# Graph attention: the projections' input made from x already turned, normalised by GpSimd with a packed table of row factors

## The edit

x is handed over a second time as the input `in_xT`, transposed by the host to (batch, feature, row). The mean and deviation are still taken from the rows; rstd and -mean*rstd of batch b + 2 are made while batch b is projected, kept side by side in `rows`, stored to HBM as 16 numbers (64 bytes) a partition, and loaded back for batch b + 1, the whole table on every partition (1 MB written). GpSimd multiplies and adds the table's entries to `xT` in place, 16 operations of 128x512 a batch. ScalarE takes relu of `xT` as the high part, VectorE the low part, both from SBUF. Batch 0 still goes the old way, with TensorE's transposes; `turned_hi` and `turned_lo` stay for it. In batch 0 the two normalisations of batches 1 and 2 are made, the second beside the value tiles, and the masks and their loads are placed otherwise (`MASK_BESIDE`, `ADJ_BESIDE`). `xs` is loaded in quarters, `v_out` holds two parts of two tiles instead of eight tiles, and `q_hh`, `q_ll` and `k_hl` become one tensor for each slot, of which the second ones belong to the attention stage.

```diff
+        xT = sb("xT", [P, C, sh.N], F32)
+        row_bc = sb("row_bc", [P, 2 * sh.N], F32)
+        rows = sb("rows", [P, 2, T], F32)
 @block.sync
+            def load_x(b, n):
+                ts = slice(n * T // X_QUARTERS, (n + 1) * T // X_QUARTERS)
+                sp.dma_start(xs[:, ts, :], x[b, ts.start * P:ts.stop * P].rearrange("(t p) n -> p t n", p=P)).then_inc(x_loaded, 16)
+            def load_turned(b, c):
+                ...
+                    sp.wait_ge(hT_lo_made, b * T + T)
+                sp.dma_start(xT[:, c, :], x_turned[b + 1, c * P:(c + 1) * P]).then_inc(xT_loaded, 16)
+            def store_rows(b):
+                sp.wait_ge(ln_steps, (b - 1) * LN_OPS + LN_OPS)
+                sp.dma_start(stat_d[b], rows[:, :, :].rearrange("p i t -> p (i t)")).then_inc(stat_stored, 16)
+            def load_rows(b):
+                sp.wait_ge(stat_stored, b * 16 + 16)
+                after(sp, x_shifted, b * H_OPS)
+                sp.dma_start(row_bc[:, :], stat_d[b + 1].rearrange("(a p) n -> a (p n)", a=1).partition_broadcast(P)).then_inc(rows_loaded, 16)
             def step(b, left):
+                if left and not masks_beside(b):
+                    for c in range(C):
+                        load_turned(b, c)
+                    load_rows(b)
                 for j in range(J):
+                    ...  # batch 0: load_turned(0, j - 1) at j = 1..4, store_rows(1) at 2, load_rows(0) at 3
+                        if left >= 3 and j >= J - X_QUARTERS:
+                            sp.wait_ge(ln_steps, (b + 1) * LN_OPS + T)
+                            load_x(b + 3, j - (J - X_QUARTERS))
+                        if left >= 2 and j == LN_AT + 1:
+                            store_rows(b + 2)
 @block.gpsimd
+            def normalise(b):
+                pool.wait_ge(xT_loaded, b * (16 * C) + 16 * C)
+                wait_apart(pool, rows_loaded, b * 16 + 16, pool_passed)
+                table = row_bc[:, :].rearrange("q (p i t) -> q i t p", p=P, i=2)
+                for h, cols in halves():
+                    ts = slice(h * T // 2, (h + 1) * T // 2)
+                    for i, op, made in ((0, ALU.mult, x_scaled), (1, ALU.add, x_shifted)):
+                        if i == 1:
+                            wait_apart(pool, x_scaled, b * H_OPS + (h + 1) * C, pool_passed)
+                        for c in range(C):
+                            part = xT[:, c, cols].rearrange("q (t p) -> q t p", p=P)
+                            nc.gpsimd.tensor_tensor(part, part, table[:, i, ts, :], op).then_inc(made, 1)
 @block.scalar
+            def next_hi(b, t):
+                act.wait_ge(v_ready, b * T + (t + 1))
+                act.wait_ge(x_shifted, b * H_OPS + C * (t // (T // 2) + 1))
+                cols = slice(t * P, (t + 1) * P)
+                nc.scalar.activation(hT_hi[:, :, cols], xT[:, :, cols], ACT.Relu).then_inc(hT_hi_made, 1)
-                    if left and j > LN_AT:
-                        relu_ln(b + 1, range(T)[3 * (j - LN_AT - 1):3 * (j - LN_AT)])
 @block.vector
+            def next_lo(b, t):
+                dve.wait_ge(hT_hi_made, b * T + T + (t + 1))
+                cols = slice(t * P, (t + 1) * P)
+                nc.vector.scalar_tensor_tensor(out=hT_lo[:, :, cols], in0=xT[:, :, cols], scalar=0.0,
+                                               in1=hT_hi[:, :, cols].bitcast(F32), op0=ALU.max,
+                                               op1=ALU.subtract).then_inc(hT_lo_made, 1)
-                    if left:
-                        turned_lo(b + 1, t)
+                    if masks_beside(b):
+                        if t < T // 2:
+                            row_stats(2, (2 * t, 2 * t + 1))
+                        if t == T // 2 - 1:
+                            layer_norm(2)
+                        if t >= T // 2:
+                            next_lo(b, t - T // 2)
+                        if t in MASK_BESIDE_V:
+                            make_masks(MASK_BESIDE_V[t])
+                    elif left:
+                        next_lo(b, t)
+                if masks_beside(b):
+                    for t in range(T // 2, T):
+                        next_lo(b, t)
 @block.tensor
                     mm.then_inc(v_ready, 1)
-                    if left:
-                        turn(b + 1, t)
```

More of the change, by code:

```diff
@@ L77, in load_qk @@
     if n < 4:
-        sp.dma_start((q_hh, q_ll)[low][tops[h], slot].bitcast(F32),
+        sp.dma_start((q_hh, q_ll)[low][slot][tops[h]].bitcast(F32),
                      qk_d[b, pair, (QHI, QLO)[low], :, half * BANK:(half + 1) * BANK]
@@ L81, in load_qk, with project_stage @@
     else:
-        sp.dma_start(k_hl[tops[h], slot, :, low * BANK:(low + 1) * BANK].bitcast(F32),
+        sp.dma_start(k_hl[slot][tops[h], :, low * BANK:(low + 1) * BANK].bitcast(F32),
                      qk_d[b, pair, (KHI, KLO)[low], :, h * BANK:(h + 1) * BANK]
                      .rearrange("(h p) n -> p h n", h=2)).then_inc(qk_loaded[slot], 16)
-def project_stage(nc, sh, ctx_outer, io, scratch, keep, early):
+def project_stage(nc, sh, ctx_outer, io, scratch, x_turned, keep, early):
     x, adj, Wq, bq, Wk, bk, Wv, bv, Wo, bo = io
-    qk_d, v_d = scratch
+    qk_d, v_d, stat_d = scratch
     mask, Wo_hi, Wo_lo, bo_bc, ident = keep
@@ L93, in project_stage @@
     J = 2 * PAIRS
+    V_PARTS = 4
+    VT = T // V_PARTS
     with ExitStack() as ctx:
@@ L108, in project_stage @@
         lo_out = sb("lo_out", [P, 2, sh.N], F32R)
-        v_out = sb("v_out", [P, PAIRS, T, P], F32)
+        xT = sb("xT", [P, C, sh.N], F32)
+        row_bc = sb("row_bc", [P, 2 * sh.N], F32)
+        v_out = sb("v_out", [P, 2, PAIRS, VT, P], F32)
         bv_bc = sb("bv_bc", [P, sh.D], F32)
@@ L119, in project_stage @@
         t3 = sb("t3", [P, T], F32)
-        rstd = sb("rstd", [P, T], F32)
-        nmr = sb("nmr", [P, T], F32)
+        rows = sb("rows", [P, 2, T], F32)
         tp = ctx.enter_context(nc.psum_tensor("tp", [P, 2, BANK], F32))
@@ L151, in project_stage @@
         qk_stored = [sem(f"qk_stored{i}") for i in range(2)]
-        v_stored = sem("v_stored")
-        v_flat = v_out[:, :, :, :].rearrange("p a t n -> p (a t n)").rearrange("p (w c n) -> p w c n", w=2, c=C)
+        v_stored = [sem(f"v_stored{i}") for i in range(2)]
+        xT_loaded = sem("xT_loaded")
+        stat_stored = sem("stat_stored")
+        rows_loaded = sem("rows_loaded")
+        x_scaled = sem("x_scaled")
+        x_shifted = sem("x_shifted")
+        pool_passed = sem("pool_passed1")
+        w_flat = xT[:, :, :].rearrange("p c n -> p (c n)").rearrange("p (w c n) -> p w c n", w=2, c=C)
         W_raw = [a[:, :, :].bitcast(F32).rearrange("p a n -> p (a n)").rearrange("p (c n) -> p c n", c=C)
-                 for a in (hi_out, lo_out)] + [v_flat[:, 0], v_flat[:, 1]]
+                 for a in (hi_out, lo_out)] + [w_flat[:, 0], w_flat[:, 1]]
         W_scale = [-1.0 / 8.0, 1.0, 1.0, 1.0]
@@ L162, in project_stage @@
         LN_AT = 4
+        X_QUARTERS = 4
+        MASK_BESIDE = {0: 0, 1: 1, 3: 2, 4: 3, 7: 4}
+        MASK_BESIDE_V = {4: 5, 5: 6, 7: 7}
+        ADJ_BESIDE = {2: 2, 3: 3, 6: 4, 7: 5}
+        ADJ_BESIDE_V = {0: 6, 2: 7}
+        H_OPS = 2 * C
         block = ctx.enter_context(nc.Block())
@@ L189, in _ @@
             load_adj(1)
[L191 to L196, removed]
+            def load_x(b, n):
+                ts = slice(n * T // X_QUARTERS, (n + 1) * T // X_QUARTERS)
+                sp.dma_start(xs[:, ts, :], x[b, ts.start * P:ts.stop * P].rearrange("(t p) n -> p t n", p=P)).then_inc(x_loaded, 16)
+            def load_turned(b, c):
+                if isinstance(b, int) and b == 0:
+                    sp.wait_ge(w_lo_made, 4)
+                else:
+                    sp.wait_ge(hT_lo_made, b * T + T)
[7 more added lines that the diff above has]
+                sp.dma_start(row_bc[:, :], stat_d[b + 1].rearrange("(a p) n -> a (p n)", a=1).partition_broadcast(P)).then_inc(rows_loaded, 16)
             def step(b, left):
@@ L203, in step @@
                         load_qk(sp, sh, qk_d, early, 0, 0, n)
+                if left and not masks_beside(b):
+                    for c in range(C):
+                        load_turned(b, c)
+                    load_rows(b)
                 for j in range(J):
+                    if masks_beside(b):
+                        if 1 <= j <= C:
+                            load_turned(0, j - 1)
+                        if j == 2:
+                            store_rows(1)
+                        if j == 3:
+                            load_rows(0)
+                        if j >= J - X_QUARTERS:
+                            sp.wait_ge(ln_steps, T)
+                            load_x(2, j - (J - X_QUARTERS))
+                    else:
+                        if left >= 3 and j >= J - X_QUARTERS:
[3 more added lines that the diff above has]
+                            store_rows(b + 2)
                     sp.wait_ge(qk_hi_made, b * J + (j + 1))
```

(107 more changed lines are left out.)

## The program it belongs to

```python
# x: (16, 1024, 512) float32; adj: (1024, 1024) of 0 and 1; 8 heads of 64
h = maximum((x - mean(x)) / sqrt(var(x) + 1e-5), 0)        # per row of 512
q, k, v = (h @ Wq + bq), (h @ Wk + bk), (h @ Wv + bv)      # split in 8 heads
scores = einsum('bqhd,bkhd->bhqk', q, k) / 8 + (1 - adj) * -1e9
o = einsum('bhqk,bkhd->bqhd', softmax(scores), v)
out = x + o @ Wo + bo
```

## Baseline

| what | value |
|---|---|
| median of three runs | 3771.94 us (3771.28 to 3773.53) |
| the profiled execution | 3774.84 us, span 3773.1 us |
| TensorE matmul busy (PE) | 3721.3 us, 99% of the span |
| TensorE weight load (PEld) | 2603.9 us, 69% |
| VectorE (DVE) | 2537.0 us, 67% |
| ScalarE (ACT) | 2232.6 us, 59% |
| GpSimd (POOL) | 1465.4 us, 39%, all of it but 0.7 us in the attention stage |
| from 220 to 1075 us: PE, DVE, ACT, POOL busy | 855.0, 343.9, 237.7, 0 us |
| the same stretch: data moved | 180 GB/s, DMA engines 48% busy, granted clock 1.00 |

### One profiled run, no edit

The page is one execution under the profiler, slowest core; times in us unless marked ns, Lnnn a source line. Parts: engine busy times, 40 slices in busy tenths (PEclk is TensorE's granted clock), DMA queues, the critical chain, the costliest instruction groups (busy, mean ns, idle before and its releaser), DMA issues. The chain is left out here.

```text
span 3773.1 us, 89817 instructions
## 1 busy us (share of the span) xinstructions
PE 3721.3 (99%) x34816; PEld 2603.9 (69%) x34816; DVE 2537.0 (67%) x5124; ACT 2232.6 (59%) x3735; POOL 1465.4 (39%) x1286
## 2 busy tenths in 40 slices
PE   7999999999998999999999999999999999999998
PEld 6888888888885666666666666666666666666665
DVE  5344343433427878778787777788787787877775
ACT  3232232232226777777777777777777777777774
POOL 0000000000004555555555555555555555555554
PEclk9999999999999999999999999999999999999999
DMA  6544544544445556555555555565555555555653
GB/s 240 190 188 162 195 189 160 199 180 182 188 172 155 144 155 162 151 159 158 155 159 156 154 161 154 153 163 154 156 160 152 160 156 156 159 157 153 163 152 93
DMA packets 295039, 618.09 MB, mean 164 GB/s; under 512 B 29200, under 2 KB 61968, under 8 KB 294672
## 3 DMA queue, kind: packets, MB, share of 16 engines
q1 hardware_dynamic: 294672, 613.01, 54.2%
HBM read 411.57 MB, written 201.33 MB: 162 GB/s over the span
## 5 line engine op out<-in xcount | busy, mean ns | idle before, releaser
L611 POOL TENSOR_SCALAR probs<-probs,recip 128x1024 f32<-128x1024 f32 x1024 | 1148.2, 1121 | 2284.5 <-DVE recip L706 2284.5
L700 DVE CUSTOM_DVE_ANT_0 probs<-s_ps,mask 128x1024 f32<-128x1024 f32 x1024 | 1245.7, 1217 | 59.7 <-PE s_ps L764 59.7
L645 ACT ACTIVATE probs<-probs,low 128x1024 f32<-128x1024 f32 x1024 | 1182.9, 1155 | 2.0 <-DVE low L700 2.0
L711 DVE COPY pT<-t_ps 128x512 f32<-128x512 f32 x1024 | 697.7, 681 | 469.8 <-PE t_ps L778 469.6
L794 PE MATMUL y_ps<-pT,v_sb 128*64 128x512 f32 x4096 | 964.8, 602 | 0.8 <-DVE pT L711 0.8
L778 PEld LDWEIGHTS t_ps<-ident,probs 64*128 64x128 f32 x16384 | 647.8, 139 | 402.3 <-issue 321.4
L651 ACT COPY pT<-t_ps 128x512 f32<-128x512 f32 x1024 | 600.6, 587 | 543.3 <-PE t_ps L778 533.2
L778 PE MATMUL t_ps<-ident,probs 64*128 64x64 f32 x16384 | 699.0, 224 | 10.7 <-DVE pT L711 10.5
L764 PE MATMUL s_ps<-k_hl,q_hh 64*128 64x512 f32 x4096 | 687.9, 412 | 7.3 <-PEq L94 4.2
L794 PEld LDWEIGHTS y_ps<-pT,v_sb 128*64 128x64 f32 x4096 | 260.9, 136 | 394.4 <-issue 368.7
L363 DVE SCALAR_TENSOR_TENSOR lo_out<-qk_ps,bqk,hi_out 128x1024 fp32r<-128x1024 f32 x128 | 164.3, 1284 | 434.9 <-ACT hi_out L274 434.9
(11 more groups left out here) (70 smaller groups left out, 4121.7 us busy)
## 6 DMA issues: line engine op xcount, KB each, us to landing
k_hl<-qk_scratch SPq DMA_DIRECT2D x512, 256.0 KB, 4.4
qk_scratch<-hi_out SPq DMA_DIRECT2D x128, 512.0 KB, 2.6
qk_scratch<-lo_out SPq DMA_DIRECT2D x128, 512.0 KB, 2.6
q_hh<-qk_scratch SPq DMA_DIRECT2D x256, 256.0 KB, 4.0
q_ll<-qk_scratch SPq DMA_DIRECT2D x256, 256.0 KB, 4.2
v_sb<-v_scratch SPq DMA_DIRECT2D x128, 512.0 KB, 5.1
v_scratch<-v_out SPq DMA_DIRECT2D x64, 512.0 KB, 2.9
xy<-in_x SPq DMA_DIRECT2D x128, 256.0 KB, 2.6
```

Of the source, the lines that this page charges most:

```text
L611: nc.gpsimd.tensor_scalar(probs[:, j, :], probs[:, j, :], recip[:, j:j + 1], 1.0, ALU.mult, ALU.mult).then_inc(normed, 1)
L645: nc.scalar.activation(probs[:, j, :], probs[:, j, :], ACT.Exp, bias=low[:, j:j + 1], scale=-1.0, accum_out=total[:, j:j + 1]).then_inc(ex ...
L700: nc.vector.tensor_tensor_reduce(probs[:, j, :], s_ps[k % 2][:, :], mask[:, qt, :], 1.0, 3.0e38, ALU.add, ALU.min, low[:, j:j + 1]).then_i ...
L711: nc.vector.tensor_copy(pT[:, slot, hd, :, 2 * qt * HD:(2 * qt + 1) * HD], t_ps[0][:, :].rearrange("p (t n) -> p t n", t=T)).then_inc(kept ...
```

## Forecast, written ahead of the run

The prediction took TensorE as the limit of the projection stage: 3772 us, less 60 for transposes removed in batches 1 to 15, plus 5 for TensorE waiting in batch 0, gives 3717 us, range 3706 to 3750.

## Timing with the edit

The edit saved 0.76% of the run time.

| | before | after |
|---|---|---|
| median | 3771.68 us (3771.28 to 3773.53) | 3743.8 us (3740.25 to 3747.24) |
| span of the profiled execution | 3773.1 us | 3738.8 us |
| last value tile evicted | 1135.45 us | 1103.11 us |
| from 150 to 1010 us: TensorE busy | 860.0 us | 849.4 us |
| the same stretch: data moved | 180 GB/s, DMA 48% busy | 234 GB/s, 64% |

The ratio is 0.9924, 95% interval [0.9912, 0.9935]: 28 us faster, where 55 us were forecast. The gain lies in the projection stage, which ends 32.3 us earlier in the profiled executions; from there to the end both take the same to 2 us.

The account below looks back on a forecast made before the run.

Parts of the forecast that it names:

- the slow case it priced: Projection stage: table's 64-byte step makes a GpSimd operation 3.9 us, second half 21 us late in 15 batches, 4032 us.
- TensorE is the limit and the transposes lie on its path, 60 us.: Projection stage: TensorE never idles; dropping 8 tiles' transposes in 15 batches, 0.50 us each, saves 60 us.
- GpSimd's 16 operations and the loads fit into the batch.: Batches 1 to 15: 21 us of GpSimd work, starting at 16 us, fits if one operation takes under 2.6 us.
- Batch 0 gives back 5 us.: Batch 0: a second normalisation among the value tiles fills VectorE, so TensorE waits, 5 us.
- VectorE and ScalarE lose about as much as they get.: Projection stage: work taken from VectorE and ScalarE about equals work added; no time was charged.

## Looking back

### Why the time fell by half of what was forecast

The change took 28 us off (3771.7 to 3743.8 us); the forecast was 55 us, 3717 us with a range of 3706 to 3750. That the measured time still lies in this range is luck: the forecast had no term for what happened, and the slow case it priced was another one. TensorE's saving came, and about 20 us of it was given back to a collision that the forecast did not have: **GpSimd's new operations block six of VectorE's seven small ones (on 8 elements a partition, they make the row factors), the low part of projection 5 comes late, and TensorE, which has two PSUM slots for the projections and needs that one for projection 7, waits for it.** With the chain of small operations moved two projections later, behind GpSimd's work, the kernel took 3723.7 us, and with GpSimd's operations cut to 8 elements it took 3723.6 us.

Step by step:

- *TensorE is the limit and the transposes lie on its path, 60 us.* Right, a little large. A batch took 69.14 us before and, from batch 2 on, 65.28 us with the collision taken away; 3.86 us in each of 15 batches is 58 us. The 0.50 us for a tile's transposes was the difference of two single spacings; over whole batches it is 0.48 us.
- *GpSimd's 16 operations and the loads fit into the batch.* Right. An operation took 1.55 us, not 1.29, far under the bound of 2.6 us. GpSimd started about 12 us after the loads were issued (11.6 to 13.0), not 16, and was done with all of its work 36 to 38 us after, where about 45 were allowed for the first half. The strongest way to the slower side, an operation three times as long because of the 64-byte step, did not come: the step with the place beside VectorE costs at most 20% of an operation.
- *Batch 0 gives back 5 us.* The size nearly came, in part by luck. Its last value tile was evicted at 103.19 us, 1.6 us later than before, though seven groups of transposes (3.4 us) before it were gone: 4.9 us. But 2.0 us of them were the collision once more: beside GpSimd one of VectorE's mask operations took 1.08 us, TensorE waited 2.0 us for VectorE and came back at the lower clock (0.92 from 85 to 107 us). With GpSimd's operations cut to 8 elements the mask took 0.69 us, the wait was 1.5 us, the clock stayed at 1.00 and the last tile came at 101.21 us. And 2.3 us more were lost at the start of batch 1, where TensorE waited 1.4 us for the low part of its input; they stayed when the collision was taken away (batch 1 took 67.4 to 67.6 us then, all later ones 65.28).
- *VectorE and ScalarE lose about as much as they get.* This is the step that failed. It counted busy time and looked at each engine by itself. In number and size VectorE's small operations at projection 4 had not changed, but GpSimd, idle in this stage before, now worked beside them. The chain grew from 1.7 us to between 6.4 and 9.3 us; every us past 6.2 made the batch one us longer, and a batch went to 66.66 us on the mean, against 65.43 us with the chain moved: 18.4 us in 15 batches. On the profiled executions the sum closes: 58 - 18.4 - 4.9 - 2.3 = 32.4 us, and the last value tile came 32.3 us earlier.

In two batches the clock added to the wait: after waits of 1.9 and 2.9 us TensorE came back at 1.2 GHz, and these batches were 3.8 and 4.8 us over the undisturbed 65.28 us, some 1.7 us of it in each by the clock. After a wait of 2.05 us in another batch it did not.

The other suspect was the traffic, up from 180 to 234 GB/s. With seven eighths of the new loads taken away and GpSimd's work kept at its time, the kernel took 3741.6 us, 2 us less, within the spread. And GpSimd work alone, added to the kernel before with no DMA, cost 7 us (3779.0 against 3771.7) when its operations ran back to back, and nothing that can be told (3774.7 against 3772.8) with 0.18 us between them. The same gaps in the changed kernel gave back 15.5 us (3728.3 us).

The Trainium skill, page "SBUF — State Buffer", section "Who interferes with whom", says that VectorE and GpSimd share a pair of SBUF ports as an exclusive lock: a VectorE instruction with two SBUF inputs, or in a two-port mode, and a GpSimd instruction that reads SBUF wait for each other: the one that starts first holds the ports for its whole length. The trace agrees as to VectorE: its small operations with two SBUF inputs took up to 1.5 us and its `tensor_scalar` up to 2.9 us, while the statistics (one input) stayed at 678 ns, the averaging at 153 ns and the low parts of the projections (one of two large inputs in PSUM) at 1.28 us. That GpSimd waits in turn is not seen here: its operation took 1.55 us with the collision and 1.56 us without.

### What to carry to other kernels

Before work is moved to an idle GpSimd, list VectorE's instructions in that stretch that read two operands from SBUF or run `tensor_scalar` on SBUF: each can wait for a whole GpSimd operation (one took 2.9 us here), so a chain of tiny ones can cost up to about their number times GpSimd's duration, whatever their size (here six times 1.55 us, and a chain of up to 9.3 us). Put such a chain where GpSimd is idle; a move by two projections was worth 20 us of 3744 here. If it can't be moved, short pauses between GpSimd's operations let more of the chain through, and "it fits by busy time" is no answer where a slot of PSUM waits for that chain.

### What the runs showed of the hardware

- A VectorE operation on 8 elements took 1.46 to 1.50 us beside back-to-back GpSimd operations of 1.55 us, again and again: they started at 205.98, 207.49 and 208.99 us, one for each GpSimd operation. With 0.18 us between GpSimd's operations slow ones and ones of 0.17 us came in turn, so two got in for each.
- VectorE's reciprocal (203 ns), statistics (678 ns) and operations with a large input in PSUM (1.28 us) were not slowed beside GpSimd.
- A GpSimd operation on 128x512 with one operand at a step of 64 bytes took 1.55 us; the contiguous one of the attention stage took 1.29 us.
- After a pause of TensorE of 1.86 us its next matmuls came 0.43 us apart for 3.5 us, then 0.23 us again; after one of 2.05 us they came 0.23 us apart almost at once.
